# A four-layer kernel: the end of layer 0's experts shares its norm between ScalarE, GpSimd and VectorE

## The chip, the cores and the metric

The kernel runs on one core of a Trainium2 chip. Its time is the device time of one execution in microseconds (us); lower is better. Engines are called as in the profile: PE (TensorE), DVE (VectorE), ACT (ScalarE), POOL (GpSimd), SP (SyncE, which here only starts transfers). Each engine runs its own instructions in order and waits for the others on semaphores.

## The reference, cut to what matters

The program computes four layers, each of an attention-like part and a part of experts, on 16 sequences of 128 tokens with 128 channels, all in float32. The change touches the last step of layer 0's experts and nothing else. What is computed there:

```python
def _layer_norm(x, gamma, beta):
    mu = jnp.mean(x, axis=-1, keepdims=True)
    var = jnp.mean(jnp.square(x - mu), axis=-1, keepdims=True)
    return (x - mu) * jax.lax.rsqrt(var + LN_EPS) * gamma + beta
...
tgt2 = jnp.einsum('bsed,bse->bsd', o, router_w)
return _layer_norm(tgt + tgt2, gamma, beta)
...
x = x + _L0_ffn_ref(_layernorm(x, axis=-1), ...)
x = x + _L1_xattn_ref(_layernorm(x, axis=-1), ctx_1024, ...)
```

`tgt` is the normalized input of the experts and `tgt2` their gated sum. Their sum is normalized once more, per token, multiplied by gamma channel by channel, and added to `x`. Beta was added to `x` in an earlier stage. Layer 1's part then starts with a norm of the new `x`.

## The kernel before, in words

A program of stages, one after another; between two stages all engines meet. `x_rows` is `x` with a token in each partition and 16 tiles of 128 columns (one per sequence); `norm_rows` has the same shape and holds the normalized input. Work goes in four quarters of 512 columns, which are four tiles each.

In the stage of layer 0's experts (`stage_l0_ffn`) eight experts take four quarters each: PE multiplies, ACT applies relu and rounds, DVE makes the remainders and the gated part, and POOL adds that part into `f_acc` (L732). After the last expert comes the end of the stage, which the change is about. For each quarter:

1. PE turns the quarter of `f_acc` back to tokens in partitions, into a bank of PSUM (L485).
2. DVE adds it to `norm_rows` (L808), takes the statistics of four tiles (`ln_stats_vector`: four at L91, four at L94, one at L96, which gives the variance plus epsilon).
3. POOL raises four values per partition to the power -1/2 (L133, `ln_gpsimd`).
4. DVE makes the four normalized tiles, (value - mean) * power (L104, `ln_scale_vector`), multiplies the quarter by gamma (L800) and adds it to `x_rows` (L802).

The order is written out by hand. DVE does step 2 of a quarter and then step 4 of the quarter before, so that POOL's power is ready when step 4 comes. ACT has no work after its last rounding (L656) until the next stage.

The next stage, `stage_l1_recurrence`, begins with its own norm of `x_rows`. There DVE makes the statistics, a small product of mean and power (L112) and one of four tiles (L115, both in `ln_shift_vector`), and ACT makes the other three tiles (L123, `ln_rows_scalar`), with the product as its bias and the power as its scale. PE then turns the tiles (L142), three products prepare the recurrence, and 128 steps follow in which PE (L1438), ACT (L1373) and DVE (L1311) wait for each other in turn. POOL multiplications by or additions of a vector that is the same for all tiles stand elsewhere too: beta is added to `x_rows` on POOL in layer 0's attention (L2055), by quarters of 256 columns.

Of the kernel before, what the change touches and what calls it, by code (L numbers as in the profile page):

```python
# [15 lines left out]
ALU = mybir.AluOpType  # L16
# [9 lines left out]
B, S, D = 16, 128, 128  # L26
T = B * S
E = 8
CH = 512
NCH = T // CH  # L30
TPC = CH // S
# [12 lines left out]
def sb(nc, ctx, name, cols, dt=F32, rows=128):  # L44
    return ctx.enter_context(nc.sbuf_tensor(name, [rows, cols], dt))


def sems(nc, prefix, names):

    bag = {}  # L50
    for n in names.split():
        bag[n] = nc.alloc_semaphore(name=prefix + n)
    return bag


def bank(g, k, n=1):
    return g.psum[:, k * BANK:(k + n) * BANK]
# [39 lines left out]
                      EPS, None, ALU.add).then_inc(n.sem["var_ready"], 1)  # L97


def ln_scale_vector(dve, n, src, c):  # L100

    dve.wait_ge(n.sem["rstd_ready"], c + 1)
    for t in range(c * TPC, (c + 1) * TPC):
        dve.tensor_scalar(n.rows[:, t * D:(t + 1) * D], src[:, t * D:(t + 1) * D], n.mv[:, t * 2:t * 2 + 1],  # L104
                          n.rstd[:, t:t + 1], ALU.subtract, ALU.mult).then_inc(n.sem["rows_ready"], 1)


def ln_shift_vector(dve, n, src, c):

    t = slice(c * TPC, (c + 1) * TPC)  # L110
    dve.wait_ge(n.sem["rstd_ready"], c + 1)
    dve.scalar_tensor_tensor(out=n.shift[:, t], in0=n.mv[:, c * 2 * TPC:(c + 1) * 2 * TPC].rearrange("p (t s) -> p t s", s=2)[:, :, 0],  # L112
                             scalar=-1.0, in1=n.rstd[:, t], op0=ALU.mult, op1=ALU.mult).then_inc(n.sem["shift_ready"], 1)
    t = (c + 1) * TPC - 1
    dve.tensor_scalar(n.rows[:, t * D:(t + 1) * D], src[:, t * D:(t + 1) * D], n.mv[:, t * 2:t * 2 + 1],  # L115
                      n.rstd[:, t:t + 1], ALU.subtract, ALU.mult).then_inc(n.sem["rows_dve"], 1)


def ln_rows_scalar(act, n, src, c):

    act.wait_ge(n.sem["shift_ready"], c + 1)
    for t in range(c * TPC, (c + 1) * TPC - 1):
        last = act.activation(n.rows[:, t * D:(t + 1) * D], src[:, t * D:(t + 1) * D], ACT.Identity, bias=n.shift[:, t:t + 1],  # L123
                              scale=n.rstd[:, t:t + 1])
    last.then_inc(n.sem["rows_act"], 1)


def ln_gpsimd(pool, g, n):

    for c in range(NCH):  # L130
        t = slice(c * TPC, (c + 1) * TPC)
        pool.wait_ge(n.sem["var_ready"], c + 1)
        pool.tensor_tensor(n.rstd[:, t], n.var[:, t], g.minus_half[:, t], ALU.pow).then_inc(n.sem["rstd_ready"], 1)  # L133


def ln_turn_tensor(pe, g, n, c):
# [335 lines left out]
def add_alloc(nc, ctx, p):  # L472
    a = Bag()
    a.sem = sems(nc, p + "add_", "turned added")
    return a
# [21 lines left out]
def steps_of(ep, n_experts):  # L497
    return [(ep, i, c) for i in range(min(2, n_experts)) for c in range(NCH)]
# [15 lines left out]
def index(ep, i, c):  # L514

    return ep * (2 * NCH) + (i * NCH + c)


def turn(ep, i, c):

    return ep * NCH + (i * (NCH // 2) + c // 2)


def over_experts_loop(eng, n_experts, body):

    if n_experts > 2:
        with eng.Fori(0, n_experts // 2 - 1) as ep:
            body(ep, False)
        body(n_experts // 2 - 1, True)
    else:  # L530
        body(0, True)


def load_expert_weights(sp, s, raw, dram, n_experts, first_is_loaded=False):

    def load(ep, i):
        sp.wait_ge(s[f"w_lo{i}"], ep)
        sp.dma_start(raw[i][:, :], dram[ds(ep * 2 + i, 1)].rearrange("o p n -> p (o n)")).then_inc(s[f"raw{i}"], 16)

    if n_experts == 1:  # L540
        load(0, 0)
        return
    if first_is_loaded:
        load(0, 1)
    with sp.Fori(1 if first_is_loaded else 0, n_experts // 2) as ep:
        for i in range(2):
            load(ep, i)
# [88 lines left out]
def dense_scalar(act, g, m, func, n_experts):  # L636
    s = m.sem

    def activate(ep, i, c, f):

        q = c % 2
        act.wait_ge(s["up"], index(ep, i, c) * FB + (f + 1))
        if f == 0:
            act.wait_ge(s[f"h_lo{q}"], turn(ep, i, c) * FB)
        if f == 0 and c == 0:
            act.wait_ge(s[f"bias{i}"], ep + 1)
        act.activation(m.h[q][:, f * CH:(f + 1) * CH], bank(g, f), func,  # L647
                       bias=m.bias[i][:, f:f + 1]).then_inc(s[f"act{f}"], 1)

    def split_hi(ep, i, c, f):  # L650
        q = c % 2
        if f == 0:
            act.wait_ge(s[f"down{q}"], turn(ep, i, c))
        act.wait_ge(s[f"act{f}"], index(ep, i, c) + 1)
        h = slice(f * CH, (f + 1) * CH)
        act.activation(m.h_hi[q][:, h], m.h[q][:, h], ACT.Copy).then_inc(s["h_hi"], 1)  # L656

    def body(ep, last):
        for step in steps_of(ep, n_experts):
            activate(*step, 0)  # L660
            for f in range(1, FB):
                activate(*step, f)
                split_hi(*step, f - 1)
            split_hi(*step, FB - 1)

    over_experts_loop(act, n_experts, body)
# [80 lines left out]
def sums_of(m, n_experts):  # L747

    return lambda c: [(m.sem[f"acc{c % 2}"], 2 * n_experts - 1 + c // 2)]


def stage_l0_ffn(nc, g, w):

    p = "f0_"
    with ExitStack() as ctx:
        n, z, r, a = Bag(), Bag(), g.f0_router, add_alloc(nc, ctx, p)
        n.hi, n.lo, n.rows, n.sem = g.x_hi, g.x_lo, g.rows, None
        m = dense_alloc(nc, ctx, p, E, g.f0_raw, g.f0_dense)
        gamma = sb(nc, ctx, p + "gamma", D)
        s = sems(nc, p, "affine scaled summed")  # L760

        z.stats, z.mv = sb(nc, ctx, p + "z_stats", 6 * B), sb(nc, ctx, p + "z_mv", 2 * B)
        z.var, z.rstd, z.rows = sb(nc, ctx, p + "z_var", B), sb(nc, ctx, p + "z_rstd", B), g.rows
        z.sem = sems(nc, p + "z_", "stats_done aggr_done var_ready rstd_ready rows_ready")
        block = ctx.enter_context(nc.Block())

        @block.sync
        def _(sp):
            load_expert_weights(sp, m.sem, m.raw, w["f0_w"], E, True)

        @block.gpsimd
        def _(pool):
            split_weights_lo(pool, m.sem, m.w_hi, m.w_lo, m.raw, 0, 0)
            pool.memset(m.acc[:, :], 0.0).then_inc(m.sem["zeroed"], 1)
            dense_gpsimd(pool, m, E)
            ln_gpsimd(pool, g, z)

        @block.tensor
        def _(pe):
            dense_tensor(pe, g, n, r, m, E, 0)  # L780
            add_tensor(pe, g, a, m.acc, sums_of(m, E))

        @block.scalar
        def _(act):
            act.dma_start(gamma[:, :], w["f0_gamma"].partition_broadcast(128)).then_inc(s["affine"], 16)
            router_scalar(act, r, "pair_bias")
            dense_scalar(act, g, m, ACT.Relu, E)

        @block.vector
        def _(dve):  # L790
            split_weights_hi(dve, m.sem, m.w_hi, m.raw, 0, 0, m.bias)
            dense_vector(dve, g, r, m, E, "pair_bias", GATE0)

            def affine(c):

                tok = slice(c * CH, (c + 1) * CH)
                rows = n.rows[:, tok].rearrange("p (t d) -> p t d", d=D)
                ln_scale_vector(dve, z, n.rows, c)
                dve.wait_ge(z.sem["rows_ready"], (c + 1) * TPC)
                dve.tensor_tensor(rows, rows, gamma[:, :].unsqueeze(1).to_broadcast([128, TPC, D]), ALU.mult).then_inc(s["scaled"], 1)  # L800
                dve.wait_ge(s["scaled"], c + 1)
                dve.tensor_tensor(g.x[:, tok], g.x[:, tok], n.rows[:, tok], ALU.add).then_inc(s["summed"], 1)  # L802

            dve.wait_ge(s["affine"], 16)
            for c in range(NCH):
                tok = slice(c * CH, (c + 1) * CH)
                dve.wait_ge(a.sem["turned"], c + 1)
                dve.tensor_tensor(n.rows[:, tok], bank(g, c), n.rows[:, tok], ALU.add).then_inc(a.sem["added"], 1)  # L808
                dve.wait_ge(a.sem["added"], c + 1)
                ln_stats_vector(dve, z, n.rows, c)  # L810
                if c:
                    affine(c - 1)
            affine(NCH - 1)
            dve.wait_ge(s["summed"], NCH)


# [1704 lines left out]
```

## Time and profile before

| what | value |
|---|---|
| median of 3 runs | 1326.41 us (1326.27 to 1329.45) |
| the profiled execution | 1324.8 us, of it the span from first to last instruction 1322.9 us |
| mean granted clock of PE | 0.929 of full |
| busy share of the span | PE 87%, DVE 68%, ACT 53%, POOL 32% |
| end of the stage: DVE's first addition to its last | 465.87 to 484.33 us |
| first instruction of the next stage on DVE | 485.38 us |

Busy shares are means over stages with different limits: in the 18 us of the third row from the bottom PE and ACT hardly work at all. The profile tells when each instruction started, how long it took, and what ended the idle time of its engine before it. On DVE an instruction may start before the one ahead has ended; the distance from start to start is what a row of them costs.

### The profile page before, as it was taken

Reading aid. Unit: us, or ns where it says so; the run is one execution under the profiler, and the core shown is the slowest. Engines: PE = TensorE matmul, PEld = TensorE weight load, DVE = VectorE, ACT = ScalarE, POOL = GpSimd, SP = SyncE. Lnnn points to the kernel's source line nnn. Section 1 sums busy time; section 2 is a strip of 40 time slices with the busy share of each in tenths; the row PEclk is TensorE's granted clock in tenths of the full one; section 3 lists DMA queues with packets and bytes.
Section 4 is the critical chain, followed back from the end, with each engine's and each line's share of the span. In section 5 each row is a group of like instructions: output and inputs, shape, how many; then the busy total and the mean of one; then the engine's idle time right before and its main releaser. Section 6 shows DMA issues by size and latency. Waiting matters only on the chain. (4 is left out here: it accounts for less than half of the span.)

```text
span 1322.9 us, 22089 instructions
## 1 busy us (share of the span) xinstructions
PE 1157.4 (87%) x7658; PEld 830.4 (63%) x7702; DVE 898.0 (68%) x1732; ACT 700.8 (53%) x1283; POOL 420.2 (32%) x454
## 2 busy tenths in 40 slices
PE   4999999779999927999689789984999999899977
PEld 3878787657777714554555455654677777546655
DVE  3687788578888883332578844655888888845646
ACT  3766666357787712232356534543555556345545
POOL 3423233223343230000235515642222232235521
PEclk9999999879999967999689979995999999999969
DMA  5000000011010000000000000001000000000001
GB/s 171 2 1 2 1 1 2 0 35 33 16 32 0 1 10 0 1 1 1 18 13 18 6 15 1 3 2 52 17 18 17 17 17 1 13 1 2 2 17 32
DMA packets 16600, 19.59 MB, mean 15 GB/s; under 512 B 6784, under 2 KB 12800, under 8 KB 16512
## 3 DMA queue, kind: packets, MB, share of 16 engines
q1 hardware_dynamic: 15792, 16.25, 4.2%
q10 hardware_dynamic: 720, 2.16, 0.5%
q8 instruction: 55, 0.90, 0.3%
q14 instruction: 33, 0.27, 0.1%
HBM read 17.36 MB, written 1.05 MB: 14 GB/s over the span
## 5 line engine op out<-in xcount | busy, mean ns | idle before, releaser
L1030 DVE TENSOR_TENSOR f_h_lo<-f_h,f_h_hi 128x512 fp32r<-128x512 f32 x128 | 124.6, 974 | 21.5 <-ACT f_h_hi L963 18.4
L677 DVE TENSOR_TENSOR f_h_lo<-f_h,f_h_hi 128x512 fp32r<-128x512 f32 x144 | 118.4, 863 | 25.5 <-ACT f_h_hi L656 25.2
L1880 DVE TENSOR_REDUCE a_top<-psum 128x8 f32<-128x1024 f32 x64 | 78.4, 1225 | 79.2 <-PE psum L1634 79.2
L955 ACT ACTIVATE f_silu<-psum 128x512 f32<-128x512 f32 x128 | 76.1, 594 | 84.8 <-PE psum L69 84.7
L647 ACT ACTIVATE f_h<-psum,f_bias 128x512 f32<-128x512 f32 x144 | 97.7, 687 | 38.3 <-PE psum L69 37.9
L67 PE MATMUL psum<-f_h_hi,f_w_hi 128*128 128x512 f32 (+1 forms) x272 | 109.8, 404 | 5.4 <-DVE f_h_lo L1030 4.6
L1773 ACT ACTIVATE a_probs_t<-psum 128x1024 f32<-128x1024 f32 x64 | 65.6, 1024 | 79.1 <-PE psum L1650 79.1
L2048 POOL TENSOR_TENSOR a_probs<-a_probs,a_rden 128x1024 f32<-128x1024 f32 x32 | 60.9, 1902 | 145.0 <-DVE a_rden L2361 145.0
L68 PE MATMUL psum<-f_h_lo,f_w_hi 128*128 128x512 f32 (+1 forms) x272 | 106.8, 393 | 0.0
L69 PE MATMUL psum<-f_h_hi,f_w_lo 128*128 128x512 f32 (+1 forms) x272 | 106.0, 390 | 0.0
L1023 DVE TENSOR_TENSOR f_h<-f_silu,psum 128x512 f32<-128x512 f32 x128 | 87.3, 683 | 25.3 <-ACT f_silu L955 23.8
L963 ACT ACTIVATE f_h_hi<-f_h 128x512 fp32r<-128x512 f32 x128 | 79.8, 623 | 35.7 <-DVE f_h L1023 35.7
L732 POOL TENSOR_TENSOR f_acc<-f_acc,f_part 128x512 f32<-128x512 f32 x36 | 53.6, 1488 | 127.1 <-DVE f_part L694 109.9
L67 PE MATMUL psum<-f_xg_hi,f_w_hi 128*128 128x512 f32 (+1 forms) x192 | 84.5, 440 | 8.5 <-DVE f_h L1023 3.8
L1108 POOL TENSOR_TENSOR f_xg_lo<-f_xg,f_xg_hi 128x512 fp32r<-128x512 f32 x32 | 41.4, 1295 | 149.3 <-ACT f_xg_hi L970 149.2
L656 ACT ACTIVATE f_h_hi<-f_h 128x512 fp32r<-128x512 f32 x144 | 86.8, 633 | 0.0
L567 POOL TENSOR_TENSOR f_w_lo<-f_raw,f_w_hi 128x1024 fp32r<-128x1024 f32 (+2 forms) x25 | 50.0, 1998 | 93.7 <-DVE f_w_hi L562 93.7
L1311 DVE TENSOR_TENSOR a_gs<-a_gate,a_state 128x16 f32<-128x16 f32 x128 | 22.4, 175 | 79.9 <-ACT a_state L1373 79.3
L69 PE MATMUL psum<-f_xg_hi,f_w_lo 128*128 128x512 f32 (+1 forms) x192 | 76.4, 398 | 0.0
L68 PE MATMUL psum<-f_xg_lo,f_w_hi 128*128 128x512 f32 (+1 forms) x192 | 76.1, 397 | 0.0
L1430 PE MATMUL psum<-pick_expert,ident_b 128*128 128x384 bf16 x339 | 74.6, 328 | 0.0
L1634 PE MATMUL psum<-a_k_own,a_q_all 32*128 32x512 f32 x256 | 72.0, 635 | 2.3 <-ACT a_q_all L1751 1.6
(314 smaller groups left out, 3053.0 us busy)
## 6 DMA issues: line engine op xcount, KB each, us to landing
f_raw<-in_f_w SPq DMA_DIRECT2D x9, 514.5 KB, 3.6
f_raw<-in_f_w SPq DMA_DIRECT2D x8, 544.0 KB, 3.5
a_qk<-in_a_w ACTq DMA_DIRECT2D x4, 512.0 KB, 7.3
f_raw<-in_f_w SPq DMA_DIRECT2D x8, 192.0 KB, 2.3
x_rows<-in_x SPq DMA_DIRECT2D x4, 256.0 KB, 9.6
ctxt<-in_ctx_t SPq DMA_DIRECT2D x4, 256.0 KB, 9.1
out_x<-x_rows SPq DMA_DIRECT2D x1, 1024.0 KB, 5.1
a_probs_t<-in_pick_expert SPq DMA_DIRECT2D x1, 512.0 KB, 3.7
```

The lines of the kernel that those rows point to most:

```text
L67: pe.matmul(out, w_hi, m_hi, start=first, stop=False)
L68: pe.matmul(out, w_hi, m_lo, start=False, stop=False)
L69: return pe.matmul(out, w_lo, m_hi, start=False, stop=last)
L647: act.activation(m.h[q][:, f * CH:(f + 1) * CH], bank(g, f), func, bias=m.bias[i][:, f:f + 1]).then_inc(s[f"act{f}"], 1)
L656: act.activation(m.h_hi[q][:, h], m.h[q][:, h], ACT.Copy).then_inc(s["h_hi"], 1)
L677: dve.tensor_tensor(m.h_lo[q][:, h], m.h[q][:, h], m.h_hi[q][:, h].bitcast(F32), ALU.subtract).then_inc(s[f"h_lo{q}"], 1)
L955: act.activation(m.silu[k % 2][0:size, :], bank(g, 2 * (k % 2))[0:size, :], ACT.Silu).then_inc(s["silu"], 1)
L963: act.activation(m.h_hi[q][0:size, h], m.h[q][0:size, h], ACT.Copy).then_inc(s["h_hi"], 1)
L1023: dve.tensor_tensor(m.h[q][0:size, h], m.silu[k % 2][0:size, :], bank(g, 2 * (k % 2) + 1)[0:size, :], ALU.mult).then_inc(s[f"used{k % 2}"], 1)
L1030: dve.tensor_tensor(m.h_lo[q][0:size, h], m.h[q][0:size, h], m.h_hi[q][0:size, h].bitcast(F32), ALU.subtract).then_inc(s[f"h_lo{q}"], 1)
L1430: pe.matmul(bank(g, NCH - 1)[:, 0:KEEP_UP], g.ident_b[:, :], g.pick_expert[:, 0:KEEP_UP], start=True, stop=True)
L1880: dve.tensor_reduce(top[b % 2][:, h * 2 * HG:(h + 1) * 2 * HG], bank(g, S_BANK, 2).rearrange("p (h t) -> p h t", t=S), AX.X, ALU.max, nega ...
```

## The change

The four tiles of a quarter are split: DVE makes the small product and the last tile with `ln_shift_vector`, ACT the other three with `ln_rows_scalar`, both as in the next stage. The multiplication by gamma goes to POOL, one instruction for each quarter. DVE's program goes over three quarters at once: step 2 of quarter c, product and tile of c-1, addition to `x_rows` of c-2. `ln_gpsimd` is cut into `ln_power_gpsimd`, so that POOL can do the power of quarter c ahead of gamma of c-1.

```diff
+def ln_power_gpsimd(pool, g, n, c):
+
+    t = slice(c * TPC, (c + 1) * TPC)
+    pool.wait_ge(n.sem["var_ready"], c + 1)
+    pool.tensor_tensor(n.rstd[:, t], n.var[:, t], g.minus_half[:, t], ALU.pow).then_inc(n.sem["rstd_ready"], 1)
...
+        z.shift = sb(nc, ctx, p + "z_shift", B)
...
-            ln_gpsimd(pool, g, z)
+
+            def scale(c):
+
+                tok = slice(c * CH, (c + 1) * CH)
+                rows = n.rows[:, tok].rearrange("p (t d) -> p t d", d=D)
+                pool.wait_ge(z.sem["rows_act"], c + 1)
+                pool.wait_ge(z.sem["rows_dve"], c + 1)
+                pool.tensor_tensor(rows, rows, gamma[:, :].unsqueeze(1).to_broadcast([128, TPC, D]), ALU.mult).then_inc(s["scaled"], 1)
+
+            pool.wait_ge(s["affine"], 16)
+            ln_power_gpsimd(pool, g, z, 0)
+            for c in range(1, NCH):
+                ln_power_gpsimd(pool, g, z, c)
+                scale(c - 1)
+            scale(NCH - 1)
...
             dense_scalar(act, g, m, ACT.Relu, E)
+            for c in range(NCH):
+                ln_rows_scalar(act, z, n.rows, c)
...
-            def affine(c):
+            def add_to_x(c):
 
                 tok = slice(c * CH, (c + 1) * CH)
-                rows = n.rows[:, tok].rearrange("p (t d) -> p t d", d=D)
-                ln_scale_vector(dve, z, n.rows, c)
-                dve.wait_ge(z.sem["rows_ready"], (c + 1) * TPC)
-                dve.tensor_tensor(rows, rows, gamma[:, :].unsqueeze(1).to_broadcast([128, TPC, D]), ALU.mult).then_inc(s["scaled"], 1)
                 dve.wait_ge(s["scaled"], c + 1)
                 dve.tensor_tensor(g.x[:, tok], g.x[:, tok], n.rows[:, tok], ALU.add).then_inc(s["summed"], 1)
...
                 ln_stats_vector(dve, z, n.rows, c)
                 if c:
-                    affine(c - 1)
-            affine(NCH - 1)
+                    ln_shift_vector(dve, z, n.rows, c - 1)
+                if c > 1:
+                    add_to_x(c - 2)
+            ln_shift_vector(dve, z, n.rows, NCH - 1)
+            add_to_x(NCH - 2)
+            add_to_x(NCH - 1)
             dve.wait_ge(s["summed"], NCH)
```

DVE's instructions of the third quarter, before (a line of the kernel, the operation, the tile written and the tiles read; `f_z_...` are the statistics of this norm):

```order
L808 TENSOR_TENSOR norm_rows<-psum,norm_rows 128x512
L91 BN_STATS f_z_stats<-norm_rows 128x6 x4
L94 BN_AGGR f_z_mv<-f_z_stats 128x2 x4
L96 TENSOR_SCALAR f_z_var<-f_z_mv 128x4
L104 TENSOR_SCALAR norm_rows<-norm_rows,f_z_mv,f_z_rstd 128x128 x4
L800 TENSOR_TENSOR norm_rows<-norm_rows,f_gamma 128x512
L802 TENSOR_TENSOR x_rows<-x_rows,norm_rows 128x512
```

The same quarter on DVE now, where lines have moved by some:

```order
L817 TENSOR_TENSOR norm_rows<-psum,norm_rows 128x512
L91 BN_STATS f_z_stats<-norm_rows 128x6 x4
L94 BN_AGGR f_z_mv<-f_z_stats 128x2 x4
L96 TENSOR_SCALAR f_z_var<-f_z_mv 128x4
L104 SCALAR_TENSOR_TENSOR f_z_shift<-f_z_mv,f_z_rstd 128x4
L107 TENSOR_SCALAR norm_rows<-norm_rows,f_z_mv,f_z_rstd 128x128
L812 TENSOR_TENSOR x_rows<-x_rows,norm_rows 128x512
```

Three of the four tiles and the multiplication are gone from DVE, and the product is new. Before, the row at L802 was of the second quarter; now the row at L812 is of the first.

POOL, from the last weights to the branch that leaves the stage, before:

```order
L732 TENSOR_TENSOR f_acc<-f_acc,f_part 128x512
L567 TENSOR_TENSOR f_w_lo<-f_raw,f_w_hi 128x1024
L732 TENSOR_TENSOR f_acc<-f_acc,f_part 128x512 x7
L133 TENSOR_TENSOR f_z_rstd<-f_z_var,minus_half 128x4 x4
L755 UNCONDITIONAL_BRANCH
```

And now, from the last additions of the experts:

```order
L729 TENSOR_TENSOR f_acc<-f_acc,f_part 128x512 x7
L124 TENSOR_TENSOR f_z_rstd<-f_z_var,minus_half 128x4 x2
L781 TENSOR_TENSOR norm_rows<-norm_rows,f_gamma 128x512
L124 TENSOR_TENSOR f_z_rstd<-f_z_var,minus_half 128x4
L781 TENSOR_TENSOR norm_rows<-norm_rows,f_gamma 128x512
L124 TENSOR_TENSOR f_z_rstd<-f_z_var,minus_half 128x4
L781 TENSOR_TENSOR norm_rows<-norm_rows,f_gamma 128x512 x2
L752 UNCONDITIONAL_BRANCH
```

The four multiplications stand between and behind the powers, the last two next to each other.

## Rows read from the trace of the kernel before

**Rows 1.** Stretches: length, busy time (instructions) by engine, PE's granted clock, DMA share, GB/s.

```profile
468.00:472.00 4.00, 0.01 (x1) 0.00 (x0) 3.83 (x17) 0.00 (x0) 2.05 (x2) 0.78 0.00 0
480.00:484.00 4.00, 0.00 (x0) 0.00 (x0) 3.86 (x10) 0.00 (x0) 0.49 (x1) 0.50 0.00 0
512.00:516.00 4.00, 4.00 (x20) 2.80 (x18) 0.66 (x4) 0.55 (x3) 0.00 (x0) 0.67 0.00 0
```

**Rows 2.** Timeline of DVE: start, us, engine, line, instruction [idle before <-releaser].

```profile
465.87 0.68 DVE L808 TENSOR_TENSOR norm_rows<-psum,norm_rows 128x512 f32<-128x512 f32 x1
466.58 0.87 DVE L91 BATCH_NORM_STATS2 f_z_stats<-norm_rows 128x6 f32<-128x128 f32 x4
467.90 0.17 DVE L96 TENSOR_SCALAR f_z_var<-f_z_mv 128x4 f32<-128x4 f32 x1
467.98 0.68 DVE L808 TENSOR_TENSOR norm_rows<-psum,norm_rows 128x512 f32<-128x512 f32 x1
...
474.69 1.11 DVE L104 TENSOR_SCALAR norm_rows<-norm_rows,f_z_mv,f_z_rstd 128x128 f32<-128x128 f32 x4
475.83 0.69 DVE L800 TENSOR_TENSOR norm_rows<-norm_rows,f_gamma 128x512 f32<-128x512 f32 x1
476.56 0.69 DVE L802 TENSOR_TENSOR x_rows<-x_rows,norm_rows 128x512 f32<-128x512 f32 x1
477.17 0.68 DVE L808 TENSOR_TENSOR norm_rows<-psum,norm_rows 128x512 f32<-128x512 f32 x1
...
483.64 0.69 DVE L802 TENSOR_TENSOR x_rows<-x_rows,norm_rows 128x512 f32<-128x512 f32 x1
485.38 0.29 DVE L91 BATCH_NORM_STATS2 a_ln_stats<-x_rows 128x6 f32<-128x128 f32 x1 [1.05 <-PEq L2451]
```

**Rows 3.** Timeline of POOL at the stage's end.

```profile
466.03 1.27 POOL L732 TENSOR_TENSOR f_acc<-f_acc,f_part 128x512 f32<-128x512 f32 x1 [1.46 <-DVE f_part L694]
468.15 1.02 POOL L133 TENSOR_TENSOR f_z_rstd<-f_z_var,minus_half 128x4 f32<-128x4 f32 x1 [0.85 <-DVE f_z_var L96]
```

**Rows 4.** Timeline of DVE, then of ACT, in the next stage's own norm.

```profile
488.17 0.15 DVE L112 SCALAR_TENSOR_TENSOR a_ln_shift<-a_ln_mv,a_ln_rstd 128x4 f32<-128x4 f32 x1
488.24 0.34 DVE L115 TENSOR_SCALAR a_ln_rows<-x_rows,a_ln_mv,a_ln_rstd 128x128 f32<-128x128 f32 x1
488.50 0.86 DVE L91 BATCH_NORM_STATS2 a_ln_stats<-x_rows 128x6 f32<-128x128 f32 x4
...
488.36 1.26 ACT L123 ACTIVATE a_ln_rows<-x_rows,a_ln_shift,a_ln_rstd 128x128 f32<-128x128 f32 x3 [27.39 <-DVE a_ln_shift L112]
```

**Rows 5.** Instructions of one line, on POOL: duration ns min/median/max, first and last start.

```profile
L732 POOL TENSOR_TENSOR f_acc<-f_acc,f_part x36: 1268/1300/1806, 289.9 to 1313.5; 128x512 f32<-128x512 f32 x36
L2055 POOL TENSOR_TENSOR x_rows<-x_rows,f_beta x8: 723/738/746, 108.3 to 267.3; 128x256 f32<-128x256 f32 x8
```

**Rows 6.** Timeline of POOL and DVE where both work at once.

```profile
133.49 1.90 POOL L2048 TENSOR_TENSOR a_probs<-a_probs,a_rden 128x1024 f32<-128x1024 f32 x1 [5.30 <-DVE a_rden L2361]
135.35 0.74 POOL L2055 TENSOR_TENSOR x_rows<-x_rows,f_beta 128x256 f32<-128x256 f32 x1
...
133.62 1.79 DVE L236 SCALAR_TENSOR_TENSOR a_ln_shift<-a_ln_mv,a_ln_rstd 128x4 f32<-128x4 f32 x1
135.33 1.10 DVE L240 TENSOR_SCALAR norm_rows<-x_rows,a_ln_mv,a_ln_rstd 128x128 f32<-128x128 f32 x2
...
440.94 0.69 DVE L677 TENSOR_TENSOR f_h_lo<-f_h,f_h_hi 128x512 fp32r<-128x512 f32 x1
441.01 1.78 POOL L732 TENSOR_TENSOR f_acc<-f_acc,f_part 128x512 f32<-128x512 f32 x1 [3.28 <-DVE f_part L694]
```

**Rows 7.** One line on DVE: duration ns min/median/max, first and last start.

```profile
L222 DVE TENSOR_SCALAR a_ln_var<-a_ln_mv x4: 170/336/816, 6.9 to 120.7; 128x4 f32<-128x4 f32 x4
```

**Rows 8.** Timeline of PE, then of ACT, where the recurrence begins.

```profile
508.62 0.80 PE L1420 MATMUL psum<-a_xn_hi,a_w_hi 128*128 128x512 f32 x1 [2.14 <-DVE a_xn_lo L1291]
...
512.95 0.18 ACT L1373 ACTIVATE a_state<-psum 128x16 f32<-128x16 f32 x1 [1.02 <-PE psum L1438]
514.15 0.18 ACT L1373 ACTIVATE a_state<-psum 128x16 f32<-128x16 f32 x1 [1.01 <-PE psum L1438]
516.23 0.18 ACT L1373 ACTIVATE a_state<-psum 128x16 f32<-128x16 f32 x1 [0.69 <-PE psum L1438]
517.11 0.18 ACT L1373 ACTIVATE a_state<-psum 128x16 f32<-128x16 f32 x1
```

**Rows 9.** Timeline of POOL: its longest two-tile instruction of 1024 columns.

```profile
17.89 2.86 POOL L2032 TENSOR_TENSOR a_w_lo<-a_qk,a_w_hi 128x1024 fp32r<-128x1024 f32 x1 [2.83 <-ACT a_w_hi L2235]
```

More of the change, by code:

```diff
@@ L97, in ln_stats_vector @@
                       EPS, None, ALU.add).then_inc(n.sem["var_ready"], 1)
[L100 to L105, printed above, removed]
 def ln_shift_vector(dve, n, src, c):
@@ L125, in ln_rows_scalar @@
     last.then_inc(n.sem["rows_act"], 1)
+def ln_power_gpsimd(pool, g, n, c):
+    t = slice(c * TPC, (c + 1) * TPC)
+    pool.wait_ge(n.sem["var_ready"], c + 1)
+    pool.tensor_tensor(n.rstd[:, t], n.var[:, t], g.minus_half[:, t], ALU.pow).then_inc(n.sem["rstd_ready"], 1)
 def ln_gpsimd(pool, g, n):
     for c in range(NCH):
-        t = slice(c * TPC, (c + 1) * TPC)
-        pool.wait_ge(n.sem["var_ready"], c + 1)
-        pool.tensor_tensor(n.rstd[:, t], n.var[:, t], g.minus_half[:, t], ALU.pow).then_inc(n.sem["rstd_ready"], 1)
+        ln_power_gpsimd(pool, g, n, c)
 def ln_turn_tensor(pe, g, n, c):
@@ L763, in stage_l0_ffn @@
         z.var, z.rstd, z.rows = sb(nc, ctx, p + "z_var", B), sb(nc, ctx, p + "z_rstd", B), g.rows
-        z.sem = sems(nc, p + "z_", "stats_done aggr_done var_ready rstd_ready rows_ready")
+        z.shift = sb(nc, ctx, p + "z_shift", B)
+        z.sem = sems(nc, p + "z_", "stats_done aggr_done var_ready rstd_ready shift_ready rows_act rows_dve")
         block = ctx.enter_context(nc.Block())
@@ L792, in _ @@
             dense_vector(dve, g, r, m, E, "pair_bias", GATE0)
-            def affine(c):
+            def add_to_x(c):
                 tok = slice(c * CH, (c + 1) * CH)
-                rows = n.rows[:, tok].rearrange("p (t d) -> p t d", d=D)
-                ln_scale_vector(dve, z, n.rows, c)
-                dve.wait_ge(z.sem["rows_ready"], (c + 1) * TPC)
-                dve.tensor_tensor(rows, rows, gamma[:, :].unsqueeze(1).to_broadcast([128, TPC, D]), ALU.mult).then_inc(s["scaled"], 1)
                 dve.wait_ge(s["scaled"], c + 1)
                 dve.tensor_tensor(g.x[:, tok], g.x[:, tok], n.rows[:, tok], ALU.add).then_inc(s["summed"], 1)
-            dve.wait_ge(s["affine"], 16)
             for c in range(NCH):
```

## The prediction, made before the changed kernel ran

> **What bounds the kernel now.** I read the stretches first, then the timeline of each engine at the end of layer 0's experts, then the same helper's rows in the next stage, and last the places where POOL and DVE work at once. The stretches show that at the end of the stage only DVE works: 3.83 and 3.86 of 4 us busy, PE and ACT at zero, POOL with a power now and then [rows 1]. DVE's timeline shows no idle time between 465.87 and the end of its last addition, 483.64 + 0.69 = 484.33; the next stage's first DVE row comes 1.05 us later, after the engines have met [rows 2]. So the path runs through DVE alone for 18.46 us, and a microsecond taken from it there is a microsecond of the kernel, unless another engine takes the place of DVE. The first quarter can't start sooner: the change leaves all before 465.87 as it is.
>
> **What DVE costs per quarter.** From start to start in rows 2: addition from PSUM 0.71, statistics to the next quarter's addition 467.98 - 466.58 = 1.40, together 2.11; four tiles 1.14 (474.69 to 475.83); gamma 0.73; addition to x 0.61. That is 4.59, of which four make 18.4.
>
> **What the change takes from DVE.** The same two helpers run in the next stage: product and one tile take 488.50 - 488.17 = 0.33 [rows 4]. So 1.14 becomes 0.33, and 0.73 goes: 1.54 less per quarter, 6.16 for four. If DVE never waited, its last addition would end at 484.33 - 6.16 = 478.17. This is the ceiling of the gain.
>
> **What the others need.** ACT's three tiles take 1.26, and begin 0.19 after the product's start [rows 4]. ACT is idle there for 27.39 us (same row), so nothing else is delayed, and no table load stands ahead of the row that follows relu and rounding in just this way. The power takes 1.02, some 0.08 behind the variance [rows 3]. Gamma on POOL is not in the trace. The addition of two 128x512 tiles takes 1.27 undisturbed [rows 3, 5]; beta, repeated over the tiles just as gamma is, takes 0.723 for 128x256 [rows 5], which is what half a quarter would cost with some 0.17 of fixed cost (2 x 0.723 - 1.27), so the repetition costs nothing and I take 1.27. Bounds: above 1.81, the longest 128x512 row of POOL [rows 5]; below 0.95, half of the 1.90 of a 128x1024 multiplication [rows 6].
>
> The Trainium skill (GPSIMD Engine Reference, "8. Key points") calls VectorE structurally about 2x faster at elementwise work, which speaks against moving gamma. Here the pair is 0.69 to 1.27, a ratio of 1.84; by the page's factor gamma would cost 1.38 as an estimate, and the end would come 0.4 us later than in my sum.
>
> **What POOL does to DVE.** This decides the sum. Beside POOL's 1.90 us multiplication, which ends at 135.39, DVE's small product took 1.79 instead of 0.15 and ended at 135.41. Of the two tiles behind it, beside beta, one was held too (1.10 for both, 0.60 would be usual). The other way about, the addition that POOL began at 441.01 behind a DVE subtraction begun at 440.94 took 1.78, not 1.27 [rows 6]. Even the small variance took up to 0.816 [rows 7]. But at 466.03 POOL added for 1.27 while DVE added from PSUM and took four statistics in their usual 0.68 and 0.87 [rows 2, 3]. So I take: POOL's 512-column instruction and DVE's variance, product, tile and addition to x exclude each other; the addition from PSUM and the statistics are free. The power, of four columns, holds nobody for long (beside it the tiles of rows 2 run as always).
>
> **The sum, quarter by quarter** (quarters 0 to 3).
> - Quarter 0 and 1 run to their variances without waits: 465.87 + 2 x 2.11 = 470.09. Product and tile of 0 follow, and the addition of 2 starts at 470.42. ACT makes tiles 470.28 to 471.54, POOL gamma 0 from 471.60 to 472.87.
> - The variance of 2, due at 472.45, is held by gamma 0 until 472.87: 0.42 lost. Product and tile of 1, x of 0 and the addition of 3 start at 472.95, 473.02, 473.28 and 473.89. Power 2 runs 473.1 to 474.1; ACT ends its tiles at 474.40; gamma 1 runs 474.46 to 475.73 beside the statistics of 3, for nothing.
> - The variance of 3 is at 475.92; product and tile of 2 from 476.00, ACT until 477.45; power 3 from 476.15 to 477.18. x of 1 takes 476.33 to 476.94. Then the product of 3 waits for its power until 477.24: 0.30 lost.
> - Gamma 2 starts at 477.51, pushed by the tile of 3 to an end at 478.87. DVE, free at 477.57, waits for it until 478.93: 1.36 lost. ACT's last tiles end at 478.71, so gamma 3 follows at once, and it and x of 2 want the same moment. If POOL goes first, x of 2 waits until 480.18 (1.25 lost) and x of 3 ends at 481.48; if DVE goes first, gamma 3 ends at 480.84 and x of 3 at 481.59.
>
> Waits of 0.42 + 0.30 + 1.36 + 1.25 = 3.33 take from 6.16 and leave 2.83. The end of the stage moves from 484.33 to about 481.5. The two gammas at the end are the new bound: two times 1.27 with two additions to x behind.
>
> **From there to the time.** The meeting of the engines costs 1.05 as before, and the next stage works on the same data. The profiled execution took 1324.8, so it would take 1322.0; it lies 1.6 below the median of the runs, 1326.41. I forecast for the median, 1326.41 - 2.83 = 1323.6, a gain of 0.21%. What a measurement of this kernel can tell from no change is about 0.3%, which is 4.0 us: 1322.4. My forecast is on the side of "the same".
>
> **Rivals.**
> - A, no exclusion where it matters (chance 0.18): POOL's reads slip between DVE's, as with the statistics. The 0.42 is gone, and what follows comes that much sooner. Of the waits 0.30 for the last power stays, 1.27 for gamma 2, and 0.70 for gamma 3, which then runs beside x of 2; the end is at 480.49: gain 3.84, 1322.6. For it speaks that gamma 1 meets free instructions anyway; against it the 1.79 of rows 6. With gamma at its lower bound of 0.95 besides, the gain is 4.3.
> - B, the clock doesn't come along (0.17). PE's clock has fallen to half in the idle stretch and rises in 512 to 516, some 6 us after PE's work began at 508.62 [rows 1, 8]; the clock is at half at the start of the next stage either way. At half, a step of the recurrence takes 514.15 - 512.95 = 1.20, at full 517.11 - 516.23 = 0.88 [rows 8]. If the rise stays at its place in time while the work comes 2.83 earlier, 2.83 us more run at half and do 0.88/1.20 of the work: 0.75 lost, gain 2.1, 1324.3. It can as well rise sooner after the work's start, which gives as much back. In my sum it moves with the work. The Trainium skill (TensorE: Matmul & The Clock Gate, "What's actually happening") says that the chip's window of activity runs free of the kernel's start, which is this rival's mechanism; one trace can't show it.
> - C, gamma is dear (0.12): gamma 0 holds the variance of 2, gamma 1 (once it is longer than the statistics of 3 leave room for) that of 3, that one the last power and so gammas 2 and 3, so nearly all that a gamma takes more is paid four times. The same walk with 1.81 instead of 1.27 ends at 483.4. Gain 0.9, 1325.5.
> - D, slower than before (0.05): the same chain of four gammas, dearer still. From 1.81 on each microsecond costs 4, so (484.33 - 483.4) / 4 = 0.22 more, 2.03 us for each gamma, uses up the gain. The dearest two-tile instruction of POOL took 2.86 [rows 9]; at that price the end comes at 484.33 + 4 x 0.83 = 487.7, 3.3 us late, 1329.7. Against it: that one has 1024 columns and waited for DVE.
> - E, the change does not do what it says, because DVE's order puts a waiting x addition ahead of the statistics (0.03): x of 0 stands behind the statistics of 2, and gamma 0 ends 0.4 before it is asked for, so it costs nothing; only if ACT's tiles came 1.3 late (a table load of that length, say) would x of 0 wait, for less than 1 us. Gain 1.9, 1324.5.
>
> **How the numbers follow.** The forecast has 0.45, A 0.18, B 0.17, C 0.12, D 0.05, E 0.03. Ends of A beyond, with dearer or cheaper gamma, a step more or less of slow recurrence, and the 0.1 to 1 us by which medians of few runs differ, widen each. Eight in ten lie between a gain of 5.0 and one of 0.5: 1321.4 to 1325.9. Faster by over 0.3% needs a gain of 4.0: half of A (0.09), the upper fifth of the forecast (0.09), and B with the clock rising sooner or runs that differ (0.07), together 0.25. Slower by over 0.3%: most of D, 0.04. Within 0.3%: the rest, 0.71.
>
> **What would show it.** In the new profile DVE's end of the stage should be at about 481.5; gamma on POOL 1.27 to 1.4 each; the variance of quarter 2 at about 0.6 instead of 0.17; DVE idle some 1.3 us before x of 2, released by POOL, and x of 2 either held to 1.9 or followed by a second wait of about 1.2. Without exclusion the variance keeps 0.17 and the end is at 480.5. For rival B the first fast step of the recurrence is read against the first PE product of that stretch: 6 us here. Wrong it would be if POOL's gamma takes 1.6 or more, or if the stages behind change by more than the shift.

## The result: 1321.87 us, a little faster, and the profile after

The changed kernel took 1321.87 us (median of 21 runs, 1319.94 to 1326.72), the one before 1326.27 on the same footing (21 runs, 1321.17 to 1330.16). The ratio is 0.9974, with a 95% interval of 0.9963 to 0.9985: 0.26% faster, on the near side of the 0.3% that can be told from no change. A second measurement of the unaltered changed kernel (below) gave 0.9989 (0.9975 to 1.0004). So the size is not well known from the runs; the timeline of the stage gives it better.

| | before | after |
|---|---|---|
| span of the profiled execution | 1322.9 us | 1320.2 us |
| DVE's first addition to the end of its last | 465.87 to 484.33: 18.46 | 465.94 to 481.18: 15.24 |
| next stage's first row on DVE | 485.38 | 482.24 |
| recurrence's first PE product (L1420, now L1433) | 508.62 | 505.48 |

The timeline of DVE after (start, us, engine, line, instruction, idle before it and its releaser) answers to [rows 2]. The first row is the variance of quarter 2, the next three are product, tile and addition to x behind it:

```profile
472.53 0.45 DVE L96 TENSOR_SCALAR f_z_var<-f_z_mv 128x4 f32<-128x4 f32 x1
472.89 0.15 DVE L104 SCALAR_TENSOR_TENSOR f_z_shift<-f_z_mv,f_z_rstd 128x4 f32<-128x4 f32 x1
472.97 0.33 DVE L107 TENSOR_SCALAR norm_rows<-norm_rows,f_z_mv,f_z_rstd 128x128 f32<-128x128 f32 x1
473.22 0.68 DVE L812 TENSOR_TENSOR x_rows<-x_rows,norm_rows 128x512 f32<-128x512 f32 x1
...
477.24 0.16 DVE L104 SCALAR_TENSOR_TENSOR f_z_shift<-f_z_mv,f_z_rstd 128x4 f32<-128x4 f32 x1 [0.30 <-POOL f_z_rstd L124]
477.32 0.34 DVE L107 TENSOR_SCALAR norm_rows<-norm_rows,f_z_mv,f_z_rstd 128x128 f32<-128x128 f32 x1
478.81 2.37 DVE L812 TENSOR_TENSOR x_rows<-x_rows,norm_rows 128x512 f32<-128x512 f32 x2 [1.15 <-POOL norm_rows L781]
482.24 0.07 DVE L1263 MEMSET a_state<- 128x16 f32 x1 [1.06 <-PEq L2464]
...
471.69 1.26 POOL L781 TENSOR_TENSOR norm_rows<-norm_rows,f_gamma 128x512 f32<-128x512 f32 x1 [0.25 <-ACT norm_rows L115]
476.10 1.10 POOL L124 TENSOR_TENSOR f_z_rstd<-f_z_var,minus_half 128x4 f32<-128x4 f32 x1 [0.42 <-DVE f_z_var L96]
477.46 2.58 POOL L781 TENSOR_TENSOR norm_rows<-norm_rows,f_gamma 128x512 f32<-128x512 f32 x2 [0.26 <-ACT norm_rows L115]
...
476.12 2.58 ACT L115 ACTIVATE norm_rows<-norm_rows,f_z_shift,f_z_rstd 128x128 f32<-128x128 f32 x6 [1.78 <-DVE f_z_shift L104]
```

The four waits of the forecast are all there. The variance lasts 0.45 instead of 0.17, since gamma 0 is at work until 472.95. The product of quarter 3 waits for its power. The first of the last two additions to x waits 1.15 for gamma 2. And these two, which stand in one row (x2), take 2.37 for what alone takes 0.61 + 0.69 = 1.30: the first is held by gamma 3, which ends at 477.46 + 2.58 = 480.04.

In the view by line (shortest, median and longest duration in ns, first and last start), the addition to x shows the same as one long instruction among four, 1.773 us, and gamma as 1.26 three times and 1.32 once:

```profile
L812 DVE TENSOR_TENSOR x_rows<-x_rows,norm_rows x4: 677/682/1773, 473.2 to 480.5; 128x512 f32<-128x512 f32 x4
L781 POOL TENSOR_TENSOR norm_rows<-norm_rows,f_gamma x4: 1261/1262/1317, 471.7 to 478.8; 128x512 f32<-128x512 f32 x4
```

### The profile page after: what moved, and what is told of

Same layout as the page of the kernel before. It is cut to its first block and busy times, and to the rows that moved or that the text cites. A ratio compares the mean times of both kernels' runs of the same rounds, so it can differ in the third digit from the quotient of the medians.

```text
span 1320.2 us, 22141 instructions
## 1 busy us (share of the span) xinstructions
PE 1160.1 (88%) x7702; PEld 830.3 (63%) x7702; DVE 893.1 (68%) x1720; ACT 705.2 (53%) x1295; POOL 424.8 (32%) x458
## 5 line engine op out<-in xcount | busy, mean ns | idle before, releaser
L1043 DVE TENSOR_TENSOR f_h_lo<-f_h,f_h_hi 128x512 fp32r<-128x512 f32 x128 | 124.6, 973 | 21.5 <-ACT f_h_hi L976 18.4
L1786 ACT ACTIVATE a_probs_t<-psum 128x1024 f32<-128x1024 f32 x64 | 65.5, 1024 | 79.1 <-PE psum L1663 79.1
```

The lines of the kernel that those rows point to most:

```text
L1043: dve.tensor_tensor(m.h_lo[q][0:size, h], m.h[q][0:size, h], m.h_hi[q][0:size, h].bitcast(F32), ALU.subtract).then_inc(s[f"h_lo{q}"], 1)
```

## The experiments

Two theories stood against each other. One is that of the prediction: what the change gains on DVE (6.16) is cut by waits, part of them for semaphores and part by exclusion, which means that a wide instruction of POOL and certain instructions of DVE don't run at the same time: the one that comes second is held. The rival says that semaphores alone do it. A second question was which half of the change the gain belongs to, and a third, why runs of one kernel lie so far apart.

### POOL beside DVE, where nobody waits for it

In the kernel before, POOL multiplies two tiles that no one needs, behind each power:

```diff
+                pool.tensor_tensor(spare[:, c * CH:(c + 1) * CH], m.raw[1][:, 0:CH], m.raw[1][:, CH:2 * CH], ALU.mult)
```

> The kernel before, with one needless POOL multiplication of two 128x512 tiles (1.27 us) into a spare tile behind each of the four powers, waiting for nothing; no engine waits for it. The end of the stage takes 18.46 us in the kernel before, from DVE's first addition to the end of its last. Theory 'exclusion' (POOL's wide instruction and DVE's variance, tiles, gamma and addition to x keep each other out): the first one falls on the variance of quarter 1 (0.4 held), the others meet tiles, gamma and x, and each holds DVE by 0 to 1.27 depending on who comes first; the stage's end takes 19 to 23 us, single DVE instructions last 1.3 to 1.9 instead of 0.69, and POOL's multiplications that come second last up to 1.9. Theory 'no exclusion' (DVE's waits in the changed kernel come from semaphores alone): 18.46 us, every DVE instruction as long as before, and the kernel's time the same.

Measured: the stage's end took 21.54 us (464.95 to 486.49), 3.08 more than before, with no semaphore added. DVE's and POOL's timeline of the second needless multiplication:

```profile
469.11 0.41 DVE L96 TENSOR_SCALAR f_z_var<-f_z_mv 128x4 f32<-128x4 f32 x1
469.44 1.10 DVE L104 TENSOR_SCALAR norm_rows<-norm_rows,f_z_mv,f_z_rstd 128x128 f32<-128x128 f32 x4
470.57 0.69 DVE L805 TENSOR_TENSOR norm_rows<-norm_rows,f_gamma 128x512 f32<-128x512 f32 x1
471.30 1.63 DVE L807 TENSOR_TENSOR x_rows<-x_rows,norm_rows 128x512 f32<-128x512 f32 x1
472.86 0.68 DVE L813 TENSOR_TENSOR norm_rows<-psum,norm_rows 128x512 f32<-128x512 f32 x1
...
470.61 1.78 POOL L781 TENSOR_TENSOR f_spare<-f_raw 128x512 f32<-128x512 f32 x1
```

POOL starts while DVE multiplies by gamma and lasts 1.78, 0.5 over its 1.27. Then DVE's addition to x, with no data in common with it, lasts 1.63 instead of 0.69. It ends at 472.93, 0.54 behind POOL's end at 472.39, a little less than the 0.69 that it takes alone: it was held until shortly before that end. Three such additions cost 0.94 each, the variance 0.25, together the 3.08. The rival without exclusion, which wanted 18.46, is out. The kernel's ratio is 1.0010 (0.9989 to 1.0032), an interval that also holds the 1.0023 of 3.08 us; the medians are 1328.08 and 1325.29. The profiled execution, 1323.30, is the second fastest of the ten, and has shorter stages later on; more on that below.

The same work was then moved beside the statistics, by waiting for the addition from PSUM instead:

```diff
+                pool.wait_ge(a.sem["added"], c + 1)
+                pool.tensor_tensor(spare[:, c * CH:(c + 1) * CH], m.raw[1][:, 0:CH], m.raw[1][:, CH:2 * CH], ALU.mult)
                 pool.wait_ge(z.sem["var_ready"], c + 1)
```

> The same needless POOL multiplications, but each starts when DVE's addition from PSUM of its quarter is done, so that its 1.27 us lie beside the statistics (1.32 us); the power follows the variance as before. Theory 'exclusion, but the statistics are free': the stage's end takes 18.46 us again (18.4 to 18.7), though POOL does as much as in the run before. Theory 'POOL at work slows all of DVE': as in the run before, 19 us or more.

Measured: 19.18 us (466.19 to 485.37), 0.72 more than before. That is outside the 18.4 to 18.7 of the first theory, and as a number it would fit the second (19 or more). The rows decide between them, as they show which instructions were held. Two quarters stand here, one of the first quarter and one of the third (variance, then POOL):

```profile
468.23 0.64 DVE L96 TENSOR_SCALAR f_z_var<-f_z_mv 128x4 f32<-128x4 f32 x1
475.65 0.17 DVE L96 TENSOR_SCALAR f_z_var<-f_z_mv 128x4 f32<-128x4 f32 x1
...
467.58 1.27 POOL L780 TENSOR_TENSOR f_spare<-f_raw 128x512 f32<-128x512 f32 x1
474.38 1.26 POOL L780 TENSOR_TENSOR f_spare<-f_raw 128x512 f32<-128x512 f32 x1 [2.04 <-DVE norm_rows L814]
```

In quarter 0 POOL is late, because it still does the experts' last addition until 467.61, and so it is with its power and the multiplication of quarter 1; both multiplications reach into the variances (0.64 and 0.41), which cost 0.48 and 0.24 more than before, all of the 0.72. In quarters 2 and 3 POOL lies beside the statistics as meant, and nothing of DVE is longer, against the second theory. So it is where POOL works, not that it works: 0.72 against 3.08 for the same instructions. The time was that of the kernel before (0.9991, 0.9973 to 1.0010).

### Each half alone

ACT's tiles alone: gamma goes back to DVE, ahead of the addition to x, the order of three quarters stays.

```diff
             def add_to_x(c):
...
+                if c not in ON_POOL:
+                    rows = n.rows[:, tok].rearrange("p (t d) -> p t d", d=D)
...
+                    dve.tensor_tensor(rows, rows, gamma[:, :].unsqueeze(1).to_broadcast([128, TPC, D]), ALU.mult).then_inc(s["scaled"], 1)
```

with `ON_POOL = ()`.

> The changed kernel with gamma back on DVE (in front of the addition to x, three quarters in turn as in the change); ACT keeps its twelve tiles, POOL does powers only. By the starts of the rows DVE's quarter is 2.11 + 0.33 + 0.73 + 0.61 = 3.78, and nothing should wait: 4 x 3.78 + 0.08 = 15.2 us for the stage's end, against 15.24 in the changed kernel and 18.46 before. So 'all of the gain is ACT's tiles, POOL's gamma gave nothing': same time as the changed kernel, 0.24% below the one before. Rival 'moving gamma to POOL gave some of the gain': stage's end of 16 us or more here, from a wait for ACT's last tiles or for the last power.

Measured: 15.17 us (466.25 to 481.42), no wait on DVE at all, and 0.9967 (0.9946 to 0.9989) of the time before, median 1322.15. Its first row, the last quarter's product and its last row:

```profile
466.25 0.68 DVE L826 TENSOR_TENSOR norm_rows<-psum,norm_rows 128x512 f32<-128x512 f32 x1
478.35 0.15 DVE L105 SCALAR_TENSOR_TENSOR f_z_shift<-f_z_mv,f_z_rstd 128x4 f32<-128x4 f32 x1
480.73 0.69 DVE L821 TENSOR_TENSOR x_rows<-x_rows,norm_rows 128x512 f32<-128x512 f32 x1
```

So all of the gain of the change, 3.22, is had without gamma on POOL. Moving gamma to POOL takes 4 x 0.73 = 2.9 us from DVE and gives just as much back in waits.

Gamma alone on POOL, with all four tiles of each quarter on DVE (the loop of the old `ln_scale_vector` instead of `ln_shift_vector`, no `ln_rows_scalar`):

> The changed kernel with all four tiles of a quarter on DVE (1.14 instead of 0.33 for product and one tile) and none on ACT; gamma stays on POOL. Theory 'with exclusion': DVE alone would need 4 x (2.11 + 1.14 + 0.61) = 15.4 us, but gamma 1 and 2 want the same moment as x and tiles, and behind the last tile stand one gamma of POOL, which holds x of 2, and x of 3: 17 to 18 us, a gain of about 1 (0.08%) over the kernel before, so most of the change's gain is ACT's tiles. Rival 'no exclusion': 16.5 or less.

Measured: 17.24 us (470.65 to 487.89), a gain of 1.22 in place. The end of its timeline, DVE and POOL:

```profile
483.39 2.06 DVE L104 TENSOR_SCALAR norm_rows<-norm_rows,f_z_mv,f_z_rstd 128x128 f32<-128x128 f32 x4
485.37 0.68 DVE L818 TENSOR_TENSOR x_rows<-x_rows,norm_rows 128x512 f32<-128x512 f32 x1
487.20 0.69 DVE L818 TENSOR_TENSOR x_rows<-x_rows,norm_rows 128x512 f32<-128x512 f32 x1 [1.15 <-POOL norm_rows L789]
...
482.95 1.64 POOL L789 TENSOR_TENSOR norm_rows<-norm_rows,f_gamma 128x512 f32<-128x512 f32 x1
485.53 1.64 POOL L789 TENSOR_TENSOR norm_rows<-norm_rows,f_gamma 128x512 f32<-128x512 f32 x1 [0.93 <-DVE norm_rows L104]
```

Both sides of the exclusion stand here: the four tiles take 2.06 instead of 1.11 beside gamma 2, and gamma 2 and 3 take 1.64 instead of 1.26 behind an addition to x. Gamma 0, which lies beside an addition from PSUM and the statistics, takes its 1.26, and the addition (475.91 to 476.59) its 0.68. The kernel's ratio was 0.9975 (0.9957 to 0.9992), lower than 1.22 us explain (0.9991, just inside the interval).

### A better split

Gamma of quarters 0 and 1 on POOL, of 2 and 3 on DVE: the same code with `ON_POOL = (0, 1)`, so that no POOL instruction stands at the end of the path.

> The changed kernel with gamma of quarters 0 and 1 on POOL and of quarters 2 and 3 on DVE. The chain of two POOL gammas at the end is gone: behind the last tile DVE does gamma 0.73, x 0.61, gamma 0.73, x 0.69, while ACT makes the last tiles. Worked out from the changed kernel's rows: tile of 3 done for DVE at 477.58, last addition ends at 480.34, 14.4 us for the stage's end, 0.8 less than the changed kernel, 4.0 less than before. Rival 'the last POOL gammas did not bound the end': no less than 15.2.

Measured: 14.39 us (467.84 to 482.23), as worked out. The end on DVE:

```profile
479.16 0.16 DVE L105 SCALAR_TENSOR_TENSOR f_z_shift<-f_z_mv,f_z_rstd 128x4 f32<-128x4 f32 x1 [0.30 <-POOL f_z_rstd L125]
479.24 0.34 DVE L108 TENSOR_SCALAR norm_rows<-norm_rows,f_z_mv,f_z_rstd 128x128 f32<-128x128 f32 x1
479.49 0.68 DVE L819 TENSOR_TENSOR norm_rows<-norm_rows,f_gamma 128x512 f32<-128x512 f32 x1
480.21 0.69 DVE L821 TENSOR_TENSOR x_rows<-x_rows,norm_rows 128x512 f32<-128x512 f32 x1
480.82 0.68 DVE L819 TENSOR_TENSOR norm_rows<-norm_rows,f_gamma 128x512 f32<-128x512 f32 x1
481.54 0.69 DVE L821 TENSOR_TENSOR x_rows<-x_rows,norm_rows 128x512 f32<-128x512 f32 x1
```

Behind the last tile DVE works without a gap, while ACT makes its last three beside gamma 2 and x of 2. The kernel took 1319.78 us, 0.9960 (0.9940 to 0.9981) of the one before. This was run once more together with the changed kernel itself, on another chip:

> Gamma of quarters 0 and 1 on POOL, of 2 and 3 on DVE, once more. The stage's end 14.4 us again, 0.8 less than the changed kernel and 4.0 less than before, so about 0.06% faster than the changed kernel on the same chip (below what the runs tell apart) and 0.31% faster than before.

> The changed kernel once more, unaltered. The stage's end should again take 15.2 us (15.24 in its first profile), so a gain of 3.2 there; its time within 0.1% of the first, 1320 to 1323 us. If the kernel's gain over the one before comes out of the stage's end alone, it is 3.2 (0.24%) give or take what the clock does in later stages (up to 3.5 us in one stage between the profiles so far). If the gain measured first, 0.26% of the fast runs (4.4 us between the medians), is of another source too, the later stages are shorter than before in this profile as well.

Measured: the split 1320.35 us, 0.9970 (0.9952 to 0.9989), its end 14.39 us again. The changed kernel 1324.3 us, 0.9989 (0.9975 to 1.0004), its end 15.26 us again (468.79 to 484.05). The expected 1320 to 1323 was missed, though the stage did the same to 0.02 us. So the difference between the two measurements of the changed kernel, 0.15%, does not arise in this stage; their intervals overlap, and it may be no more than scatter. Taken together, the mean of the 33 runs of the changed kernel is 1323.0 and that of 84 of the kernel before 1325.8; single runs of one kernel scatter with a standard deviation of 1.8 to 3.2 us, so the gain is 2.9 give or take 1. The 22 runs of the split have a mean of 1320.7.

### How far the end counts, and where runs differ

The kernel before with ten needless multiplications of DVE behind its last addition to x:

```diff
+                if c == NCH - 1:
+                    for i in range(10):
+                        dve.tensor_tensor(spare[:, i * CH:(i + 1) * CH], m.raw[1][:, 0:CH], m.raw[1][:, CH:2 * CH], ALU.mult)
```

> The kernel before with ten needless DVE multiplications of two 128x512 tiles behind the last addition to x: 10 x 0.61 to 0.73 = 6.1 to 7.3 us on DVE's path and nothing else. Theory 'a microsecond at this end is a microsecond of the kernel': 0.46 to 0.55% slower, the next stage's first row later by as much, and the clock's rise in the recurrence moves along to within 1 us. Rival 'the clock stays at its place and takes or gives back a part': the recurrence's stage is longer or shorter by 0.5 us or more than the 150.85 us of before, always by the same sign.

Measured: they took 6.10 us in place, as expected, and the next stage's first row came 7.53 us behind the start of the last addition to x (486.31 to 493.84) instead of 1.74, 5.8 more. But the kernel took only 1.0025 (1.0009 to 1.0042) of the time, 3.3 us. The upper end of the interval is 5.6, so the first theory is missed by the runs, if narrowly. In the profile of this kernel the recurrence's stage lasts 148.82 us, from 493.84 to 642.66, against 150.85 before: 2.0 us shorter, as the second theory allows. Its steps on ACT:

```profile
519.01 0.18 ACT L1377 ACTIVATE a_state<-psum 128x16 f32<-128x16 f32 x1 [2.70 <-PE psum L1442]
520.21 0.18 ACT L1377 ACTIVATE a_state<-psum 128x16 f32<-128x16 f32 x1 [0.50 <-PE psum L1442]
521.11 0.18 ACT L1377 ACTIVATE a_state<-psum 128x16 f32<-128x16 f32 x1 [0.71 <-PE psum L1442]
521.99 0.18 ACT L1377 ACTIVATE a_state<-psum 128x16 f32<-128x16 f32 x1 [0.69 <-PE psum L1442]
```

One step at 1.20 us and then steps of 0.90 and 0.88; the kernel before has four of 1.20, two of whose rows stand in [rows 8]. The clock came 3.5 us behind the product that opens the recurrence (517.09), at about 520.6, where in the kernel before it came some 6 us behind. That is 3 x 0.32 = 1 us. The other microsecond lies behind the last step, where PE turns the result back. These are its 16 products, first in the kernel before, then here:

```profile
630.76 3.56 PE L485 MATMUL psum<-ident,a_ln_rows 128*128 128x128 f32 x16 [1.21 <-ACT a_ln_rows L1363]
638.27 1.97 PE L485 MATMUL psum<-ident,a_ln_rows 128*128 128x128 f32 x16 [1.21 <-ACT a_ln_rows L1367]
```

In the kernel before, the clock had fallen to half there (0.50 in the stretch from 632 to 634); here it was full (1.00 from 638 to 640). From the last step to the next stage it is 8.18 us instead of 9.28.

That the longer idle stretch brings this about is not shown. The kernel with gamma on POOL only, whose stage's end is 1.22 us shorter than before, has a recurrence of 149.03 with the same two marks: two slow steps instead of four, and 1.97 us for the same 16 products. And the profiled execution of the longer end is the slowest of its ten (1333.28): it is 2.7 us late before the end of the stage begins (468.53 against 465.87), and loses 1.7 us more in layer 3's attention (121.10 against 119.38). So the 3.3 us of the runs aren't explained by this one profile.

The stages further on show the same thing on a larger scale. The length of a stage is taken from the first DVE row of one to that of the next:

| profile | recurrence | layer 1's experts | layer 2's attention |
|---|---|---|---|
| before | 150.85 | 122.74 | 131.71 |
| changed | 151.01 | 122.69 | 131.93 |
| changed, again | 150.71 | 122.67 | 131.83 |
| gamma on DVE | 150.99 | 122.71 | 131.75 |
| split | 150.88 | 121.08 | 130.45 |
| split, again | 150.62 | 121.33 | 130.20 |
| POOL beside | 150.50 | 121.37 | 128.21 |
| POOL beside statistics | 149.86 | 122.64 | 132.02 |
| gamma on POOL only | 149.03 | 122.67 | 131.73 |
| end longer | 148.82 | 122.66 | 131.61 |

None of these kernels changes anything in these stages. Early in each of them PE's clock is at half, and when it rises differs; in layer 2's attention it rises, falls and rises again. This is a stretch early in that stage (length, busy time and instructions of PE, PEld, DVE, ACT and POOL, PE's granted clock, DMA share, GB/s) of the kernel before:

```profile
775.00:795.00 20.00, 18.38 (x85) 11.73 (x85) 7.85 (x10) 5.57 (x10) 2.49 (x5) 0.85 0.00 1
```

and of POOL beside DVE, whose stage is 3.5 us shorter:

```profile
775.00:795.00 20.00, 18.21 (x87) 9.80 (x88) 9.08 (x11) 6.43 (x11) 5.29 (x9) 0.95 0.00 1
```

The second one had more of the full clock (0.95 against 0.85, and 0.79 against 0.72 in the 20 us ahead); together that is 0.17 of 20 us, or 3.4 us of full clock. In this profile the shorter stages more than made up for its longer end: 3.08 lost, 3.5 and 1.4 won back in the two stages of the table, and a span of 1321.5.

What lies ahead of the change differs as well. DVE's first row of layer 0's experts starts between 270.14 and 274.40 us in the ten profiles, and at 271.14 and 273.96 in the two of the changed kernel.

Whether the split's two shorter stages, found in both of its profiles, are chance or follow from its start times is open. The mean of its runs lies 5.1 us below that of the kernel before, 1.1 more than the 4.07 us of its stage's end; with 22 runs this 1.1 is not clear of the scatter (give or take 1.3).

## Why the prediction was right, and where its steps were off

The forecast was 1323.6, a gain of 2.83 or 0.21%, "the same" at 0.71. The median is 1321.87 and lies in the range (1321.4 to 1325.9) close to its lower end; the interval of the ratio holds 0.21%, and so does that of the second measurement. For the profiled execution it expected 1322.0, and 1322.10 came. That this is so close is partly luck: the end of the stage gave 0.39 us more than the sum, and the stages behind it took some 0.4 us more than in the profile before. By the forecast's own steps:

- **DVE is the path, and 6.16 us go from it.** Confirmed: the end is 3.22 shorter and the next stage's first row 3.14 earlier; with gamma back on DVE the quarter of 2.11 + 0.33 + 0.73 + 0.61 gave the 15.17 us that it adds up to.
- **Gamma costs 1.27.** It took 1.26 in three and 1.32 in one case. Rival C, dear gamma, and with it D, slower than before, are out. The power took 1.10 to 1.11 in three of four quarters, not the 1.02 of the sum. What lengthens it is not shown; beside the four DVE tiles of the kernel before it takes 1.03.
- **Exclusion.** Confirmed, in place and by type. The needless multiplications show it for the variance and the addition to x, and that the statistics are free; gamma on POOL only shows it for the tiles, and that the addition from PSUM is free. Rival A is out.
- **The waits of 3.33** were the mis-sized term: they came to about 2.95. The variance lost 0.28 (0.42 forecast), the product of quarter 3 waited 0.37 with its hand-over (0.30), x of 2 waited 1.23 (1.36) and was held for 1.07 (1.25). The reason is one that the sum left out: a held DVE instruction goes on some 0.1 to 0.2 before POOL's recorded end. The variance ended at 472.98, so that its 0.17 began at about 472.81, with POOL's end at 472.95; x of 2 ended at 478.81 + 1.77 = 480.58, so that its 0.69 began at about 479.9, with POOL's end at 480.04. And the tile of quarter 3 pushed gamma 2 by 0.05 only (1.32 instead of 1.26), not by 0.09. Where gamma 3 and x of 2 wanted the same moment, POOL was ahead, as in the first of the two cases of the sum.
- **From there to the time.** Span and stage's end agree to 0.5 us (2.7 and 3.2). The recurrence's clock rose in the stretch from 511 to 512, some 6.5 us behind the product at 505.48, against 6 before: it came along, less half a microsecond. Rival B, a clock that stays, did not happen in this pair. But what it rests on is real and larger than I priced: later stages shift by 1.4 to 3.5 us from profile to profile. The range had room for it. Of the 4.4 us between the two medians the stage's end explains 3.2; the other 1.2 is not traced, and in the second measurement the medians (1324.30 and 1325.06) are only 0.8 apart.
- **What the prediction did not ask.** "The two gammas at the end are the new bound" is right for this order, and the split shows it (0.85 us less without them). But it says nothing of what the change would give without POOL's part. The answer is: the same, a stage's end of 15.17 us against 15.24 with gamma on POOL in all quarters.

The Trainium skill (GPSIMD Engine Reference, "8. Key points") names contention with VectorE instructions that have two SBUF inputs or run in a 2-port mode. The runs agree: the addition to x, with two inputs in SBUF, was held for 0.94 in three cases, and the addition from PSUM, with one, kept its 0.68. Variance and tiles have one tensor in SBUF as their input and were held all the same; no run here shows in which mode they ran. Its factor of about 2 in speed is 1.26 to 0.69 here, 1.83.

## What to carry to other kernels

Work moved from a busy DVE to POOL is free only if it lies beside DVE instructions that POOL doesn't hold, here statistics and those that read PSUM; list what DVE does in those microseconds first, and keep POOL off the last link, where DVE waited 1.23 us for one gamma here and was held 1.07 us by the next. Ask of each half of a change what it gives alone: here ACT's tiles, in the order of three quarters in turn, gave everything, and gamma half on POOL gave 0.8 us more where gamma wholly on POOL gave nothing. When the expected gain is below the scatter of runs (here 3 us against 1.8 to 3.2 us of standard deviation), take the size from the timeline of the stage, and compare the lengths of the stages that weren't changed before giving a time to a cause.

## What the runs showed of the hardware that was not expected

- A DVE instruction of four values per partition (the variance, 0.17) is held by a POOL multiplication just as a wide one is: it took 0.64 beside the first needless multiplication near the statistics. POOL's power, also of four values, holds nobody: beside it (479.46 to 480.49 in the kernel before) DVE's four tiles took their usual 1.11.
- The exclusion works both ways and costs POOL too: 1.64 and 1.78 instead of 1.26 when it comes second.
- 6.10 us of added work at the end of a stage cost 3.3 us (1.2 to 5.6) of the kernel. In the one profile taken, the recurrence behind it was 2.0 us shorter, with PE's clock at full sooner at its start and still at full at its end; that the added work does this is not shown.
- Identical stages differed by up to 3.8 us (128.21 to 132.02) between profiles, as PE's clock was at half for a longer or shorter part of them; what lies ahead of layer 0's experts differed by 4.3 us (270.14 to 274.40).
